# A state-space stage walked quarter by quarter on all engines, and tail values computed in one wide product

**Trace summary.** The page is one execution under the profiler, slowest core; times in us unless marked ns, Lnnn a source line. Parts: engine busy times, 40 slices in busy tenths (PEclk is TensorE's granted clock), DMA queues, the critical chain, the costliest instruction groups (busy, mean ns, idle before and its releaser), DMA issues.

```text
span 1026.5 us, 16538 instructions
## 1 busy us (share of the span) xinstructions
PE 893.8 (87%) x5662; PEld 627.2 (61%) x5662; DVE 750.7 (73%) x1600; ACT 523.2 (51%) x1662; POOL 222.4 (22%) x255
## 2 busy tenths in 40 slices
PE   3958899899995899899989489989998758998998
PEld 2635357777753545677766254667876535556886
DVE  7776655999668565589965866569995677557987
ACT  4723664544371466554457058654445525665444
POOL 8044101122105400122200630012220233002222
PEclk9978998999896889889998699989998969998999
DMA  5000000000100000000010000000000000000000
GB/s 177 2 1 0 1 1 1 2 1 13 36 2 0 1 1 1 1 1 2 13 35 2 0 1 1 2 1 1 3 12 12 2 0 1 1 1 0 2 12 12
DMA packets 11603, 9.13 MB, mean 9 GB/s; under 512 B 9856, under 2 KB 10112, under 8 KB 11520
## 3 DMA queue, kind: packets, MB, share of 16 engines
q1 hardware_dynamic: 11520, 8.08, 2.8%
HBM read 5.72 MB, written 2.36 MB: 8 GB/s over the span
## 4 chain that ended last, share of the span: by engine, by line
PE 72%; DVE 19%; ACT 5%; issue 2%; POOL 1%; DMA 0%; DVEq 0%
PE PS L1375 9%; PE PS L1362 5%; PE PS L1366 5%; PE PS L1367 4%; PE PS L1363 4%; PE PS L1236 4%; DVE km L854 4%; PE PS L1269 3%; PE PS L1251 3%; DVE km L885 3%; PE PS L1173 3%; PE PS L1282 2%; PE PS L1098 2%; PE PS L1129 2%; PE PS L1272 2%; PE PS L1273 2%
## 5 line engine op out<-in xcount | busy, mean ns | idle before, releaser
L700 ACT ACTIVATE sg<-PS 128x384 f32<-128x384 f32 x264 | 129.3, 491 | 167.7 <-PE PS L1363 162.8
L1037 DVE TENSOR_TENSOR tg<-sg,PS 128x384 f32<-128x384 f32 x264 | 143.4, 548 | 15.7 <-ACT sg L700 11.6
L492 POOL TENSOR_TENSOR km<-tg,km 128x384 f32<-128x384 f32 x88 | 89.1, 1012 | 287.1 <-DVE tg L1037 234.1
L1046 DVE TENSOR_TENSOR km<-tg,km 128x384 f32<-128x384 f32 x176 | 124.4, 707 | 9.3 <-ACT km L694 3.4
L1375 PE MATMUL PS<-km,w2t 128*64 128x192 f32 x1056 | 106.1, 337 | 2.5 <-DVE km L1046 2.5
L641 ACT ACTIVATE t<-PS,ex 128x128 f32<-128x128 f32 x256 | 89.5, 362 | 23.4 <-DVE ex L896 23.4
L1362 PE MATMUL PS<-xs,w1h 128*128 128x384 f32 x264 | 101.4, 384 | 0.0
L1366 PE MATMUL PS<-xs,w3h 128*128 128x384 f32 x264 | 94.9, 359 | 2.5 <-DVE tg L1037 2.5
L1367 PE MATMUL PS<-xs,w3l 128*128 128x384 f32 x264 | 90.9, 344 | 0.0
L1363 PE MATMUL PS<-xs,w1l 128*128 128x384 f32 x264 | 90.7, 344 | 0.0
L1375 PEld LDWEIGHTS PS<-km,w2t 128*64 128x64 f32 x1056 | 68.4, 137 | 31.9 <-issue 21.2
(11 more groups left out here) (199 smaller groups left out, 1952.6 us busy)
## 6 DMA issues: line engine op xcount, KB each, us to landing
img<-in_x_dram SPq DMA_DIRECT2D x8, 288.0 KB, 3.9
out_dram<-ot SPq DMA_DIRECT2D x16, 144.0 KB, 2.3
km<-in_up_dram SPq DMA_DIRECT2D x2, 704.0 KB, 8.2
wt<-in_small_dram SPq DMA_DIRECT2D x1, 704.0 KB, 6.8
cst<-in_consts_dram SPq DMA_DIRECT2D x1, 544.0 KB, 5.5
w2t<-in_down_dram SPq DMA_DIRECT2D x1, 352.0 KB, 8.9
km<-in_small_dram SPq DMA_DIRECT2D x1, 192.0 KB, 5.5
km<-in_experts_dram SPq DMA_DIRECT2D x1, 64.0 KB, 6.5
```

Of the source, the lines that this page charges most:

```text
L492: nc.gpsimd.tensor_tensor(hh[:, n % HH], tg[:, n % 3], wbs[:, c % 2], ALU.mult).then_inc(s_hp.sem, 1)
L700: A(sg[:, n % 2], PS[:, n % 2, 0:CW], ACT.Silu).then_inc(s_sg.sem, 1)
L1037: V.tensor_tensor(tg[:, n % 3], sg[:, n % 2], PS[:, 2 + n % 2, 0:CW], ALU.mult).then_inc(s_tg.sem, 1)
L1046: V.tensor_tensor(hh[:, n % HH], tg[:, n % 3], wbs[:, c % 2], ALU.mult).then_inc(s_hd.sem, 1)
```

**Old kernel.**

- median of 3 runs: 1025.38 us (1025.01 to 1029.12)
- profiled execution: 1028.25 us, span 1026.5 us
- TensorE busy: 893.8 us, 87%
- VectorE busy: 750.7 us, 73%
- ScalarE busy: 523.2 us, 51%
- GpSimd busy: 222.4 us, 22%
- chain that ended last: TensorE 72%, VectorE 19%, ScalarE 5%
- granted TensorE clock, mean: 0.913

**Computes.**

```python
h = tok(x)                                   # convolution, first attention
# state-space layer on layernorm(h)
B_elems = x.astype(complex64) @ B_norm.T
_, states = associative_scan(_binop, (L_elems, B_elems), axis=1)
h = h + (states @ C.T).real
# transformer block on layernorm(h)
xr = _rmsnorm(x, ln1_w)                      # x is the layernorm of h
q, k, v = xr @ wq.T, xr @ wk.T, xr @ wv.T    # 4 query heads, 2 key heads of 16
q = q * cos + _rotate_half(q) * sin          # k likewise
att = softmax(where(causal, q @ k.T / 4, -1e30))
x = x + (att @ v) @ wo.T
...                                          # 8 experts, the best 2 of each token
```

**Modification.** The state-space stage is written as functions of one quarter, and each engine calls them in a new fixed order. The tail unit's eight narrow value products per image pair become two products over all 128 channels and all 128 tail rows; the value rows of the last 16 keys lie in a tile of 128 partitions that is zero below them, and the copy out of PSUM takes each head group's own 32 columns. The projection writes to the start of the bank. The routing tile gets 40 columns in place of 72.

```diff
# tiles, set-up
-        wtok = both("wtok", [TC, NT, 72])
+        wtok = both("wtok", [TC, NT, 40])
+        va = both("va", [128, PAIRS, 128])
...
-        on = [t[:, 2, 0:2 * S] for t in t4]
+        on = [t[:, 2, 0:2 * S].rearrange("q (r s) -> q r s", r=2) for t in t4]
...
-        TURNS = ((0, 0), (0, 1), (1, 0), (0, 2), (1, 1), (0, 3), (1, 2), (1, 3))
...
+                nc.gpsimd.memset(va[st][:, :, :], 0.0).then_inc(s_pk, 1)
# GpSimd
-                for n, h in TURNS:
+                def rotated(n, h):
...
+                unrotated(0)
+                unrotated(1)
+                unrotated(2)
+                unrotated(3)
+                rotated(0, 0)
+                rotated(1, 0)
+                rotated(0, 1)
+                rotated(1, 1)
+                rotated(0, 2)
+                rotated(1, 2)
+                rotated(0, 3)
+                rotated(1, 3)
# ScalarE
-                norm(1, 0)
+                def statistics(h):
+                    log(1, 2, h, rms, 2, 1 + EPS_RMS)
+                    log(1, 1, h, rstd, 0, 1.0)
+                    root(2, h, rms)
+                    root(1, h, rstd)
+
+                square(1, 0)
+                statistics(0)
+                square(1, 1)
+                statistics(1)
+                square(1, 2)
+                statistics(2)
+                square(1, 3)
+                statistics(3)
...
-                    A(vt[st][0:QB, PAIRS:, :].rearrange("q i e -> q (i e)"), PS[0:QB, 4 * st + 1, :],
-                      ACT.Copy).then_inc(s_v2e.sem, 1)
+                    A(va[st][0:QB, :, :].rearrange("q i e -> q (i e)"), PS[0:QB, 4 * st + 1, :], ACT.Copy).then_inc(s_v2e.sem, 1)
...
-                        A(pt[st][:, 0:QA], b[:, 0:QA], ACT.Copy)
-                        A(pt[st][0:QB, QA:2 * QA], b[0:QB, QA:2 * QA], ACT.Copy).then_inc(s_pt2.sem, 1)
+                        A(pt[st][:, 0:2 * QA], b[:, 0:2 * QA], ACT.Copy).then_inc(s_pt2.sem, 1)
# VectorE
-                normed(0)
-                for n, h in TURNS:
-                    if n == 0 and h < 3:
-                        normed(h + 1)
-                    rotate(n, h)
+                scanned(0)
+                turned_back(0)
+                scanned(1)
+                turned_back(1)
+                joined(0)
+                scanned(2)
+                joined(1)
+                turned_back(2)
+                normed(0)
+                scanned(3)
+                joined(2)
+                turned_back(3)
+                normed(1)
+                joined(3)
+                normed(2)
+                rotate(0, 0)
+                rotate(0, 1)
+                rotate(0, 2)
+                normed(3)
+                rotate(1, 0)
+                rotate(1, 1)
+                rotate(0, 3)
+                rotate(1, 2)
+                rotate(1, 3)
...
-                    V.tensor_copy(on[st], PS[:, 4 * st + 3, 0:2 * S]).then_inc(s_on.sem, 1)
+                    b = PS[:, 4 * st + 3]
+                    V.tensor_copy(on[st][:, :, 0:QA], b[:, 0:2 * QA].rearrange("q (r s) -> q r s", r=2))
+                    for j in range(2 * NKV):
+                        e, o = slice(HP * j, HP * j + HP), 2 * QA + 2 * QB * j
+                        last = V.tensor_copy(on[st][e, :, QA:S], b[e, o:o + 2 * QB].rearrange("q (r s) -> q r s", r=2))
+                    last.then_inc(s_on.sem, 1)
# TensorE
+                states_out(0)
+                centred(1, h2, 0)
+                states_out(1)
+                var(1, 0)
+                centred(1, h2, 1)
+                queries(0)
+                states_out(2)
+                var(1, 1)
+                centred(1, h2, 2)
+                var(1, 2)
+                states_out(3)
+                queries(1)
+                centred(1, h2, 3)
+                queries(2)
+                var(1, 3)
+                keys(0)
+                keys(1)
+                queries(3)
+                keys(2)
+                keys(3)
+                values_in2(0)
                 values_in2(1)
...
-                            if kind == p:
-                                last = mm(b[e, :, 0:QA], vt[st][:, i, e], pt[st][:, 2 * QA * kv:2 * QA * (kv + 1)], start=True, stop=True)
-                            elif kind == 2:
-                                o = 2 * QB * (2 * p + kv)
-                                mm(b[e, :, QA:S], vt[st][:, i, e], pt[st][:, o:o + 2 * QB], start=True, stop=False)
-                                last = mm(b[e, :, QA:S], vt[st][0:QB, PAIRS + i, e], pt[st][0:QB, QA + o:QA + o + 2 * QB],
-                                          start=False, stop=True)
+                    if kind < 2:
...
+                    else:
+                        o = b[:, 2 * QA:3 * QA]
+                        mm(o, vt[st][:, i, :], pt[st][:, 0:QA], start=True, stop=False)
+                        last = mm(o, va[st][:, i, :], pt[st][:, QA:2 * QA], start=False, stop=True)
```

More of the change, by code:

```diff
@@ L417, in _ @@
             for st in range(2):
+                nc.gpsimd.memset(va[st][:, :, :], 0.0).then_inc(s_pk, 1)
+            for st in range(2):
                 nc.gpsimd.memset(ot[st][:, :, :], 0.0).then_inc(s_out[st], 1)
@@ L461, in _, with unrotated @@
                         nc.gpsimd.tensor_tensor(part(zin[st][:, k], a), part(t[:, i], a), part(t[:, j], a), op).then_inc(s_ra.sem, 1)
-                for h in range(4):
+                def unrotated(h):
                     st, a = h // 2, h % 2
@@ L530, in _ @@
             act.wait_ge(s_pset, 7)
+            act.wait_ge(s_pk, 4)
             nc.scalar.preload_act_table_set("natural_log_exp_and_others")
@@ L574, in _, with square, log @@
                 attn1_out(2 * U1 - 1)
+                def square(n, h):
+                    s = norms[n]
+                    if n == 3:
+                        act.wait_ge(s_h3.sem, pair_ready(r, h))
+                        A(piece(sq, h), piece(h3, h), ACT.Square).then_inc(s["sq"].sem, 1)
+                    else:
+                        act.wait_ge(s["cen"].sem, s["cen"].half(r, 1, h))
+                        A(piece(sq, h), bank(h, 0), ACT.Square).then_inc(s["sq"].sem, 1)
+                def log(n, m, h, dst, e, scale):
+                    act.wait_ge(norms[n]["var"].sem, norms[n]["var"].half(r, 1, h))
+                    A(piece(dst, h), bank(h, 1), ACT.Ln, bias=eps[:, e:e + 1], scale=scale).then_inc(norms[m]["ln"].sem, 1)
@@ L576, in norm, with root @@
+                def root(m, h, dst):
+                    act.wait_ge(norms[m]["ln"].sem, norms[m]["ln"].half(r, 1, h))
+                    A(piece(dst, h), piece(dst, h), ACT.Exp, scale=-0.5).then_inc(norms[m]["rs"].sem, 1)
                 def norm(n, e):
-                    s = norms[n]
                     for h in range(4):
[L580 to L605, removed]
@@ L607, in _ @@
-                norm(0, 0)
-                norm(1, 0)
+                        square(n, h)
+                    for h in range(5):
+                        if h < 4:
+                            log(n, n, h, rstd, e, 1.0)
+                        if h >= 1:
+                            root(n, h - 1, rstd)
+                norm(0, 0)
+                def statistics(h):
[3 more added lines that the diff above has]
+                    root(1, h, rstd)
@@ L782, in _ @@
                                        op0=ALU.mult, op1=ALU.subtract).then_inc(s_dset, 1)
-            dve.wait_ge(s_pk, 2)
+            dve.wait_ge(s_pk, 4)
             for r in range(ROUNDS):
@@ L848, in _, with scanned @@
                                         ALU.mult).then_inc(s_rm.sem, 1)
-                for h in range(4):
+                def scanned(h):
                     st, a = h // 2, h % 2
@@ L855, in _, with turned_back @@
                                              ALU.add).then_inc(s_sc.sem, 1)
+                def turned_back(h):
+                    st, a = h // 2, h % 2
                     dve.wait_ge(s_sc.sem, s_sc.half(r, 2, h))
@@ L859, in _, with joined @@
                                         two_tables(rot[:, k:k + 2, :]), ALU.mult).then_inc(s_rb.sem, 1)
-                for h in range(4):
+                def joined(h):
                     dve.wait_ge(s_y.sem, s_y.half(r, 1, h))
@@ L926, in residual @@
                     t = slice(i * S, (i + 1) * S)
-                    V.tensor_tensor(h3[st][:, t], xl[st][:, t], PS[:, 4 * st + 3, 2 * S:3 * S], ALU.add).then_inc(s_h3.sem, 1)
+                    V.tensor_tensor(h3[st][:, t], xl[st][:, t], PS[:, 4 * st + 3, 0:S], ALU.add).then_inc(s_h3.sem, 1)
                 attn2_max(0)
@@ L1091, in _ @@
             pe.wait_ge(s_pset, 7)
-            pe.wait_ge(s_pk, 2)
+            pe.wait_ge(s_pk, 4)
             pe.wait_ge(s_down, 16)
@@ L1165, in _, with centred, var @@
                         value1(w - 1)
[L1167 to L1175, removed]
-                    s = norms[n]
[L1177 to L1182, removed]
+                def centred(n, src, h):
```

(52 more changed lines are left out.)

**Forecast.** VectorE's ordered work and waits were taken to bound the state-space stage, and TensorE the second attention. The sum was 1025 - 11 (order) - 10 (tail values) = 1004 us, range 984 to 1017.

**After the run.** Run time went down by 3.4%.

The changed kernel takes 989.72 us in the median of 4 runs (984.67 to 992.38), against 1025.2 us before: 0.9656 of it, 95% interval 0.9589 to 0.9723, against the four runs of the kernel before in the same job (1017.79 to 1029.12). The kernel before varies by itself: of its 20 runs beside the experiments five took 1007.5 to 1017.9 us at a mean granted clock of TensorE of 0.92 to 0.93, and the ratios of the experiments are taken against such runs, while fifteen took 1022.7 to 1031.6 us at about 0.91, as did the profiled execution of before (span 1026.5 us, clock 0.913).

A forecast was written before the change was run, and what follows sets the result against it.

The forecast's parts named there:

- 21 were summed: Whole kernel: 11 us from the state-space order plus 10 us from the tail values, taken off 1025 us.
- The order gains by overlap: State-space stage: early joins, norms and queries fill VectorE's idle 10.4 us; last key rotation ends some 4 us earlier.
- The rival: Scan to key rotation: the sooner clock is the whole gain, 31.5 us, about 1006 us with filler; no chance given.
- the walk of the order: State-space stage: stepping the new order through by profiled durations, joins 0 and 1 each delaying the next scan about half a microsecond.
- The masks: Key masks, 6.89 us: wait a good microsecond for GpSimd's last key combine, leaving about 2.8 us gained a round.
- The tail values: Second attention: two wide products for eight small save 0.9 us for each of 32 units, 28 us of TensorE time.
- over half to be given back: Second attention: VectorE's in-order chain takes back over half, keeping 0.6 of 1.8 us for each of 16 pairs, 10 us.

**Why the prediction was right or wrong.**

The forecast was 1004 us with a range of 984 to 1017; the kernel came to 989.72 us, faster as forecast and inside the range, but the gain was 35.5 us where 21 were summed. The main cause of the measured gain is the new order of the state-space stage, about 16 us: from VectorE's first scan to its last rotation of a key quarter a round fell from 36.4 to 31.5 us, while the key masks behind it grew from 6.9 to 7.6 us. With the new order alone the kernel took 1004.1 us. The wide tail values are worth about 9 us, 2.2 us a round at an equal clock; with them alone it took 1006.8 us. The rest of the 38.8 us between the two profiles, about 14 us, is TensorE's granted clock, for which the forecast had no term. These 14 us are not shown to be the work of the change: four of 13 later runs of the kernel before had a mean clock of 0.92 to 0.93 and took 1012.7 us on average, and against these the changed kernel (989.1 us on average, 0.93 to 0.94) gains 23.6 us, near the 21 that were summed.

**The order gains by overlap (right in kind; its size came out partly by luck).** Filling VectorE's idle time was to end the last key rotation 4 us sooner; it ended 4.9 us sooner. But the idle time fell by only 3.3 us a round (10.4 to 7.2 on average); the other 1.6 us is VectorE's own work, which got shorter. The rival was that TensorE, busy sooner, merely gets its full clock back sooner. With the clock held up by matmuls that nobody reads, the old order took 34.3 us and the new one 29.7 us in the one round that kept the full clock: 4.6 us apart at an equal clock, 3.5 of them idle time of VectorE and 1.0 its shorter work. So the order gains without the clock's help, most of it by overlap. With the masks' 0.7 us taken off, it gave 4.1 us a round where 2.8 were forecast.

**What the walk of the order missed: VectorE's scans got shorter.** The walk took every scan at its old mean. The scan groups, before and after (busy us, mean ns of one):

```profile
L854 DVE TENSOR_TENSOR_SCAN km<-decay,km 128x288 f32<-128x288 f32 x32 | 39.7, 1278 | 0.0
```

```profile
L878 DVE TENSOR_TENSOR_SCAN km<-decay,km 128x288 f32<-128x288 f32 x32 | 32.6, 1059 | 0.0
```

The same 32 scans cost 7.1 us less, 1.8 us a round. In the second round the last quarter's two scans take 1.51 us together, with GpSimd idle for nearly all of it; the first quarter's take 2.62 us beside GpSimd's adds. The Trainium skill, page "SBUF — State Buffer", section "Who interferes with whom", says that a VectorE instruction with two SBUF inputs contends with a GpSimd instruction that reads SBUF; the scan has two such inputs, and these rows agree. Against that, the joins (VectorE's adds of a quarter's output to the stream) held the following work up longer than forecast, which was half a microsecond for each of the first two: in the second round VectorE waited 0.30, 1.43, 0.93 and 1.96 us ahead of the four. The shorter scans more than made up for it.

**The masks: right in size to half a microsecond, wrong in mechanism.** They were to wait over 1 us for GpSimd's last key combine. They never wait: in the second round that combine ends 2.2 us after the last rotation, and the first three masks, which need only the first two quarters, last 2.5 us. They run slower instead. The mask group's durations in the kernel after (ns, min/median/max):

```profile
L933 DVE TENSOR_SCALAR km<-k,cst x48: 473/476/1277, 96.3 to 828.2; 128x512 f32<-128x512 f32 x48
```

A mask costs 0.47 us, and up to 1.28 us beside GpSimd. The second round's masks before and after, busy time of the whole mask stretch, before above, after below (stretch, its length, then busy us of TensorE, its weight loads, VectorE, ScalarE and GpSimd, granted clock, DMA share, GB/s):

```profile
354.40:361.30 6.90, 4.63 (x19) 1.88 (x17) 6.90 (x14) 2.90 (x5) 3.35 (x3) 1.00 0.00 0
```

```profile
338.58:346.20 7.62, 6.64 (x34) 3.54 (x33) 7.62 (x14) 4.58 (x8) 4.56 (x5) 1.00 0.00 0
```

GpSimd works 1.2 us longer beside them, since its adds now end later than VectorE's rotations, and the masks take 0.7 us longer. That was read from the traces and not tried by itself.

**The tail values (right at an equal clock).** TensorE was to save 0.9 us a unit, the narrow copies to cost 0.7 us, and over half to be given back, leaving 0.6 us a pair. The 0.9 rested on 0.54 us for the wide products, read from a row of the projection's weight loads; its matmuls hold TensorE for 0.59 us (396.06 to 396.65) and the wide products measured 0.44, so the misreading cost little. The 0.41 us that the projection was said to wait already is idle time of weight loads too: TensorE's matmuls were busy for all 14.00 us of that pair. The unit saved 0.97 us (1.41 to 0.44), the four copies measure 0.78 us, and a pair at full clock went from 14.00 to 13.44 us. Without the copies a pair takes 11.84 us: of 2.16 us saved, 1.60 come back through VectorE's ordered chain of copy, projection, residual and copy. With the copies, and so the values of the last 16 queries, left out the kernel took 965.5 us.

**The sum fell short for want of the clock.** The forecast took the attention as TensorE-bound at the one clock of the pair that it read (1.00), and one round as standing for all four. In the profile before, three of four rounds' attention ran at 0.94 and took 60.7 to 60.8 us, the other at 0.99 took 58.1; after, all four are at 0.97 or 0.98. At an equal clock the attention gained 2.2 us a round (57.73 to 55.54 at 1.00), against 3.6 us between the profiles: 1.4 us a round, near 6 us in all, is clock. The rest of the round, unchanged but for the columns of the routing tile, gained another 7.8 us, of which 6.1 us lie between the experts' last product on VectorE and the next round's first attention. In the profile before (columns as above), that stretch had a low clock in its first and third time:

```profile
267.68:283.24 15.56, 13.60 (x70) 10.50 (x71) 5.30 (x11) 4.48 (x9) 0.00 (x0) 0.78 0.24 58
521.58:534.10 12.52, 10.56 (x70) 8.54 (x71) 5.22 (x11) 4.46 (x9) 0.00 (x0) 1.00 0.29 71
```

The same 70 matmuls take 15.56 us at 0.78 and 12.52 at 1.00; after, all three take 12.5 us at 1.00. These are the same instructions at other clocks, not work removed. That is also why the gains of the two halves don't add against the median of 1028 us that the kernel before had in 13 runs: 24 us with the order alone, 21 with the tail values alone, 38 with both. Each of the three differences contains stretches that ran at a low clock in the kernel before and not after; stage by stage the two parts are about 16 and 9 us. In the old order, matmuls that nobody reads kept the clock at 1.00 from the first scan to the last key rotation, where it was 0.72, and that stretch fell from 36.4 to 34.3 us. The Trainium skill, page "TensorE: Matmul & The Clock Gate", section "What's actually happening", says that "the default state is throttled, and activity releases the throttle"; these rows agree.

What stays open is why the clock dips in a given round's attention or not: the same instructions did either in one execution (57.7 to 60.7 us with the order alone). The size of the clock's part is therefore an average over few rounds, and whether the change itself makes the dips rarer isn't shown.

**What to carry to other kernels.**

When an engine walks several pieces through a chain of others, put the early pieces' later steps between its steps on the late ones, and price each step by whether another engine works beside it, not by its mean. Before a saving on the busiest engine is counted, add what its in-order consumer gets to do: here four 0.18 us copies took back three quarters of it. And for a kernel with idle stretches on TensorE, compare stages at equal granted clock, since unchanged stages can move with it, and take the base from several executions: the kernel before took 1007 to 1032 us.

**What the runs showed of the hardware that was not expected.**

- 35 matmuls a round that nobody reads kept the granted clock of the old order's scan stretch at 1.00 in all four rounds, where it had been 0.72, and took 2 us off that stretch. The kernel took 1003 to 1009 us in four runs; without them it took 1007 us once and 1023 to 1032 us six times.
- The same 70 matmuls behind the experts took 12.5 us at a granted clock of 1.00 and 15.6 us at 0.78, within one execution.
- A VectorE mask of 128x512 that takes 0.47 us alone took up to 1.28 us beside GpSimd, and a pair of scans 2.62 us in place of 1.51 us.
- A copy of 32x32 out of PSUM takes 0.184 us, over two fifths of the 0.42 us that the 128x256 one takes.
